# Two-layer cross-attention: the float32 exponentials of three pairs in twelve kept in PSUM instead of an SBUF ring

## The diff under test

For pairs 2, 6 and 11 ScalarE writes the float32 exponential over the scores it read, in the same PSUM bank; VectorE casts (pair 2) and subtracts from there. Before TensorE writes the pair two further on into that bank, it waits for VectorE's subtraction as well. The other nine pairs use the ring as before, and a ring slot's next writer waits for the last pair that really used it.

```diff
@@ shifted_scores, TensorE
                 wait(pe, exp_done, v * PAIRS + (c - 1))
+                if LO_ON_DVE[(c - 2) % PAIRS]:
+                    lo_ready(pe, v - (c < 2), (c - 2) % PAIRS)
                 for n in range(2):
@@ exponentials, ScalarE
-                hi_ready(act, v, c - 3)
-                lo_ready(act, v, c - 3)
-                nc.scalar.activation(e_ring[0:KEYS, c % 3, :], src, ACT.Exp, scale=SCALE).then_inc(exp_done, 1)
+                if LO_ON_DVE[c]:
+                    nc.scalar.activation(src, src, ACT.Exp, scale=SCALE).then_inc(exp_done, 1)
+                else:
+                    back = next(n for n in (3, 6, 9, 12) if not LO_ON_DVE[(c - n) % PAIRS])
+                    hi_ready(act, v, c - back)
+                    lo_ready(act, v, c - back)
+                    nc.scalar.activation(e_ring[0:KEYS, c % 3, :], src, ACT.Exp, scale=SCALE).then_inc(exp_done, 1)
@@ halves, VectorE
-                ring, at = e_ring[0:KEYS, c % 3, :], c % 4
+                ring, at = sc[0:KEYS, 2 + c % 2, 0:PAIR] if LO_ON_DVE[c] else e_ring[0:KEYS, c % 3, :], c % 4
```

## What the kernel has to compute

```python
def layer(query, key_value, Wq, bq, Wk, bk, Wv, bv, Wo, bo, gamma, beta):
    Q = split_heads(query @ Wq.T + bq)          # (8, 16, 224, 32)
    K = split_heads(key_value @ Wk.T + bk)      # (8, 16, 750, 32)
    V = split_heads(key_value @ Wv.T + bv)
    attn = softmax(einsum('bhqd,bhkd->bhqk', Q, K) / sqrt(32), axis=-1)
    x = query + merge_heads(einsum('bhqk,bhkd->bhqd', attn, V)) @ Wo.T + bo
    return layer_norm(x) * gamma + beta
x = layer(x, ctx_1024, *weights_0)
out = layer(x, ctx_1024, *weights_1)
```

## The kernel as it stood

| | before |
|---|---|
| time, median of 3 runs | 1770.46 us |
| span of the profiled execution, which is the only time given of it | 1760.9 us |
| mean granted clock of TensorE in it, share of full speed | 0.933 |
| TensorE busy | 1554.2 us (88%) |
| VectorE busy | 1281.5 us (73%) |
| ScalarE busy | 1019.2 us (58%) |
| GpSimd busy | 876.0 us (50%) |
| e_lo on VectorE | 192 times, 0.870 us each |
| e_lo on GpSimd | 576 times, 1.262 us each |
| float32 exponential on ScalarE | 768 times, 0.544 us each |

### One profiled run, no edit

The page is one execution under the profiler, slowest core; times in us unless marked ns, Lnnn a source line. Parts: engine busy times, 40 slices in busy tenths (PEclk is TensorE's granted clock), DMA queues, the critical chain, the costliest instruction groups (busy, mean ns, idle before and its releaser), DMA issues.

```text
span 1760.9 us, 36469 instructions
## 1 busy us (share of the span) xinstructions
PE 1554.2 (88%) x10944; PEld 1456.4 (83%) x10944; DVE 1281.5 (73%) x1968; ACT 1019.2 (58%) x2161; POOL 876.0 (50%) x681
## 2 busy tenths in 40 slices
PE   5789899898998989898879898999989898998983
PEld 5789799797988979788778887988989897997973
DVE  3577867777676777866757778778778777778774
ACT  3566566565665656555556565665656566565652
POOL 3355545454454544545445455554455456455543
PEclk8889999898999989999889899999989899999987
DMA  5456656474755746647366565655757466575642
GB/s 148 105 92 115 124 87 118 94 114 81 115 100 93 112 82 109 122 92 133 76 129 102 121 112 91 106 109 86 113 100 113 79 105 118 83 114 100 94 57 37
DMA packets 127918, 179.59 MB, mean 102 GB/s; under 512 B 30128, under 2 KB 83504, under 8 KB 127792
## 3 DMA queue, kind: packets, MB, share of 16 engines
q1 hardware_dynamic: 127792, 178.18, 58.1%
HBM read 49.30 MB, written 11.01 MB: 34 GB/s over the span
## 4 chain that ended last, share of the span: by engine, by line
PE 50%; DVE 15%; SPq 12%; DMA 10%; issue 8%; POOL 3%; ACT 2%; DVEq 0%; ACTq 0%; POOLq 0%
PE proj L479 10%; PE proj L480 10%; PE proj L481 10%; PE sc L540 5%; PE sc L559 4%; DVE row_max L760 4%; SPq L400 4%; DMA pv_wide<-pv_sb 4%; PE pv L574 4%; PE pv L575 4%; SPq L398 4%; PE sc L541 3%; DMA q_stack<-stage_hi 2%; DVE y_sb L840 2%; SPq L444 2%
## 5 line engine op out<-in xcount | busy, mean ns | idle before, releaser
L912 POOL TENSOR_TENSOR e_lo<-e_ring,e_hi 125x448 fp32r<-125x448 f32 x576 | 721.1, 1262 | 813.4 <-ACT e_ring L689 567.5
L760 DVE TENSOR_REDUCE row_max<-sc 112x1 f32<-112x752 f32 x512 | 477.7, 933 | 209.8 <-PE sc L541 204.9
L689 ACT ACTIVATE e_ring<-sc 125x448 f32<-125x448 f32 x768 | 416.7, 544 | 30.9 <-PE sc L559 19.9
L574 PE MATMUL pv<-e_hi,v_sb 125*65 125x224 f32 x1536 | 382.1, 278 | 13.9 <-POOL e_lo L912 11.4
L575 PE MATMUL pv<-e_lo,v_sb 125*65 125x224 f32 x1536 | 377.2, 275 | 0.0
L685 ACT ACTIVATE e_hi<-sc 125x448 fp32r<-125x448 f32 x576 | 312.4, 542 | 100.1 <-PE sc L559 97.5
L559 PE MATMUL sc<-q_stack,k_stack 128*125 128x224 f32 x1536 | 311.4, 290 | 6.2 <-ACT e_ring L689 4.2
L540 PE MATMUL sc<-k_stack,q_stack 96*112 96x376 f32 x512 | 198.0, 387 | 116.5 <-DVE row_max L760 87.2
L559 PEld LDWEIGHTS sc<-q_stack,k_stack 128*125 128x125 f32 x1536 | 260.8, 198 | 25.9 <-ACT e_ring L689 18.1
L479 PE MATMUL proj<-w_hi,c_hi 128*125 128x256 f32 x768 | 230.2, 300 | 32.8 <-POOL w_lo L901 20.9
L670 ACT ACTIVATE stage_hi<-proj,cols 128x376 fp32r<-128x376 f32 (+2 forms) x192 | 102.1, 532 | 236.7 <-PE proj L481 211.4
(11 more groups left out here) (81 smaller groups left out, 2675.8 us busy)
## 6 DMA issues: line engine op xcount, KB each, us to landing
k_stack<-stage_hi SPq DMA_DIRECT2D x256, 187.5 KB, 4.3
k_stack<-stage_lo SPq DMA_DIRECT2D x128, 187.5 KB, 4.9
raw<-in_ctx_t SPq DMA_DIRECT2D x62, 375.0 KB, 3.3
q_stack<-stage_hi SPq DMA_DIRECT2D x256, 56.0 KB, 3.9
pv_wide<-pv_sb SPq DMA_DIRECT2D x128, 112.0 KB, 2.7
raw<-in_w_pieces SPq DMA_DIRECT2D x28, 256.0 KB, 3.4
q_stack<-stage_lo SPq DMA_DIRECT2D x128, 56.0 KB, 4.1
pv_wide<-pv_sb SPq DMA_DIRECT2D x256, 28.0 KB, 3.7
```

The lines of the kernel that those rows point to most:

```text
L574: nc.tensor.matmul(target, values, e_hi[0:KEYS, c % 4, n * SQ:(n + 1) * SQ], start=(kt == 0), stop=False)
L689: nc.scalar.activation(e_ring[0:KEYS, c % 3, :], src, ACT.Exp, scale=SCALE).then_inc(exp_done, 1)
L760: nc.vector.tensor_reduce(row_max[0:QH, j // 2, qt, j % 2:j % 2 + 1], sc[0:QH, 0:2, 0:SPAN], AX.XY, ALU.max).then_inc(max_done, 1)
L912: nc.gpsimd.tensor_tensor(e_lo[:, c % 4, :], e_ring[0:KEYS, c % 3, :], f32(e_hi[:, c % 4, :]), ALU.subtract).then_inc(e_lo_pool, 1)
```

## Timing with the edit

New time over old: 1.032, so slower.

The kernel after takes 1821.12 us (median of 5 runs, 1819.24 to 1829.14) against 1767.72 us before (5 runs, 1761.64 to 1772.1): a ratio of 1.032, with a 95% interval of 1.029 to 1.035, or 53 us more. The profiled execution of after took 1829.14 us, its span is 1827.3 us, and TensorE's mean granted clock was 0.936 (0.933 before).

What follows compares the result with a forecast made beforehand. TensorE, busy for 88% of the span, was taken to bound the kernel. 1770 us plus 83 for X4's stalls plus 25 for X1's minus 40 given back made 1838; the forecast was 1836 us, 8 times in 10 between 1790 and 1880.

Steps and rivals of the forecast that it cites:

- X4 stalls 2.0 us in the second and third orders: TensorE before X4, close behind X2: waits about 2.0 us for VectorE's subtraction of pair 2, 16 items per order.
- The estimate for the subtraction from PSUM: VectorE's subtraction of 448 columns read from PSUM: estimated at 0.71 us, from 0.60 us for 376 and 0.42 for 256.
- The first order stalls 1.2 us, 19 us in all: TensorE before X4 in the first order, one step further behind X2: about 1.2 us, 16 items, within the 83 us.
- X1 waits 0.4 us for pair 11 in every group, 25 us: TensorE before X1 of the next group: waits 0.4 us for pair 11's subtraction in 64 groups, 25 us.
- 40 us come back: Given back: ScalarE's ring waits, VectorE's shorter subtractions, and later waits shrinking as VectorE catches up; 40 us for all.
- The way that I called the strongest to a faster kernel: VectorE's relief takes more from existing row-maximum waits than new waits add: about 1755 us; chance of faster 0.06.

## Looking back

### Why the prediction was right: the stall of one pair, and where its sizes were off

The prediction was 1836 us, between 1790 and 1880, and the kernel took 1821 us. Xc is TensorE's step that writes the scores of pair c into one of two PSUM banks, Yc the one that multiplies the pair's exponentials by the values, S a score tile for the row maxima, and K0 a projection.

**The main cause of the measured 53 us is the new wait in front of X4.** The bank that X4 overwrites is now held until VectorE has subtracted pair 2, and in the second and third of the four orders of steps X4 comes only three short steps behind X2, while VectorE first takes a row maximum and a low half. TensorE stands for 2.0 us there in each of 32 groups, 64 us with 0.7 us in the first order. Three runs show it from three sides: the wait added to the kernel before, with nothing moved into PSUM, cost 116 us; the change without pair 2 took 1747.6 us, 16 us under its kernel before (1763.5); the change for pair 2 alone cost 77 us. And when VectorE took pair 2 ahead of that row maximum and low half, the gap in front of X4 fell from 64 to 37.5 us and the loss from 53 to 27 us.

- *X4 stalls 2.0 us in the second and third orders.* Right: 2.01 us in the trace, 63 us in all. The estimate for the subtraction from PSUM was 0.71 us and it measured 0.62; the cast, which was left at the 0.38 us that it took from the ring in SBUF, measured 0.61 from PSUM. The two misses partly cancel.
- *The first order stalls 1.2 us, 19 us in all.* Wrong: 0.7 us in all. The subtraction of pair 2 there had already ended, by the median, 2.4 us ahead of X4 in the trace of before, because TensorE stands at S1 for a row maximum first (39 us in 15 groups). I had not read that order in the trace and argued from the list of steps.
- *X1 waits 0.4 us for pair 11 in every group, 25 us.* Wrong: 4.3 us in front of X1. The 0.4 us was read from one group. In before X1 starts ahead of the end of that subtraction by a median of 0.35 us in the first order and 0.02 us in the second, and behind it in the other two. The subtraction of pair 11 from PSUM is also shorter (0.90 us to 0.61).
- *40 us come back.* Over-sized. The waits in front of S and Y did shrink, by 28 us together, but TensorE's idle time in front of X0 grew by 10 us, in three pauses of 3.2 to 3.6 us. With pair 2 alone in PSUM, S and Y had 19 us less and X0 and X2 14 us more, and 63 us of stall cost 77 us: net, the stall gave nothing back. Pairs 6 and 11 alone gained 16 us. That this comes from VectorE's shorter subtraction is likely and not shown by itself: only pair 11's became shorter, as pair 6's had taken 0.63 us from the ring already.
- *What I left out: the clock.* Behind 11 of 31 stalls in the changed kernel the granted clock was at the lower level, 1.2 GHz, during the projection K0, which cost about 1.5 us each time; X4 to X5 took 18 us more in all. With the wait alone it was 23 of 31 and 43 us. Over the whole span the time at the lower clock did not grow (about 235 us in both executions), so that the 18 us is the cost at this place and not the clock's net share.

The two profiled spans differ by 66 us (1827.3 - 1760.9). By the intervals between one X and the next, in the changed kernel and before: X3 to X4 in the second and third orders 68 us more, X4 to X5 there 18 us more, X11 to the X0 of the first order, where the three pauses stand, 9 us more, the first order 22 us less, all the rest 7 us less. Of the 22 us, 20 lie between X3 and X4 (12 us of it idle time; of the rest, matmuls had 50 us at the lower clock there instead of 81), and the change without pair 2 has 21 us less there too. The cause of the three pauses, for which the profile shows no releaser, stays open: the three changed kernels that hold pair 2 in PSUM have two or three of them each, the kernel before, the one with the wait alone and the one without pair 2 have none. The medians differ by 53 us, as the profiled execution of the changed kernel was the slowest of its five, 8 us above their median, and that of before lies under its median.

The prediction's terms were 83 + 25 - 40 = 68 us. Two of its three stalls were over-sized by 18 and 21 us, the clock was missing, and the give-back was too high. That the sum came out near was luck of these terms; the one large term, X4 in two orders, was right.

The way that I called the strongest to a faster kernel, that VectorE's relief outweighs the new waits, is real and just smaller: it is what remains when pair 2 is left out, 16 us. GpSimd's subtractions hardly shortened, 1.26 to 1.24 us each.

### What to carry to other kernels

When a buffer is to hold a value for longer, look for the next writer of that buffer in each order of steps, and read from the trace when the last reader ends and when that writer starts: here, for pair 2 in the kernel before, -2.64 us (the writer too early) in two orders, and +2.4 and +3.4 us in the others. All but 0.7 us of the stall came from the two negative ones. So take the move where the distance is positive or about nothing, and leave the others: pairs 6 and 11, with medians from -0.35 to +3.3 us, alone gave 0.9%. The relief need not be the same for every pair: the subtraction of pair 11 became shorter, that of pair 6 did not.

### What the runs showed of the hardware

- VectorE's subtraction of 448 columns took 0.62 us with one input in PSUM, each time alike (0.56 to 0.63), beside a GpSimd subtraction too. With both inputs in SBUF it took between 0.56 and 1.60 us, about 1.45 us beside a GpSimd subtraction that reads SBUF. The Trainium skill, "SBUF — State Buffer", section "Who interferes with whom", says that a `tensor_tensor` with both inputs in SBUF contends with GpSimd's reads; the traces agree, 1.08 us on average for pair 2 from the ring and 0.62 us from PSUM.
- The cast of 448 float32 columns took 0.38 us from SBUF by the median (the slowest 1.99 us) and 0.61 us from PSUM. For ScalarE, writing the exponential over its scores in PSUM (0.542 us) cost what writing it to SBUF costs (0.543 us).
- A stall of TensorE of 2.0 us was followed by the lower clock in 11 of 31 cases, one of about 2.5 us in 23 of 31, and one of 1.2 us in none of 31. I had not expected a stall this short to cost anything beyond itself.
